# First-step flags taken from a list of eight, and diffusion products moved in between the logits tiles

## The edit

1. In the first step the flags no longer come from a pass over all tiles: the sum up to the eighth listed value is kept (`reach`), and the tie flag compares the number of listed values equal to `cut` with the number that may stay (`quota`). The second step keeps the pass (`flags_of_sums`).
2. In both steps, where `quota` is below one, which means that the upper end `cand` of the bracket was already met by the sum above it, `cut` becomes `cand`.
3. In the first step TensorE runs one product of the first diffusion group after each logits tile (bank 6) instead of all eleven after the last one. In the second step it makes `hT` times `U2`'s second weights for one tile after each logits tile, and ScalarE takes each such product after the exponentials of the tile; before, these eleven products ran and were taken during the second search.
4. During the second search ScalarE takes one product of the second group after every second tile, from the first bisection on.

```diff
-            def logits(s):
+            def logits(s, beside):
...
                     last.then_inc(s_logit, 1)
+                    beside(t)
 
+            def weighted_rows(u, t):
+
+                step_done(times_hT(bank(step_bank(), D, ROWS[t]), u[:, :, 1, :], t))
+
             def diffuse(u, w):
 
-                for t in range(T):
-                    step_done(times_hT(bank(step_bank(), D, ROWS[t]), u[:, :, 1, :], t))
                 pe.wait_ge(*step_freed(steps_made[0] - 1))
...
+            def first_product(dst, kd, c, k):
+                c0, cw = CHUNKS[c]
+                return nc.tensor.matmul(dst, h[0:ROWS[k], k, kd * P:(kd + 1) * P], adjT[0:ROWS[k], k, c0:c0 + cw],
+                                        start=(k == 0), stop=(k == T - 1))
+
+            def first_group(k):
+
+                last = first_product(bank(6), 0, 0, k)
+                if k == T - 1:
+                    step_done(last)
+
             project_qk(0, hT)
-            logits(0)
             pe.wait_ge(s_s_ready, 1)
+            logits(0, first_group)
             for kd in range(KD):
-                for c0, cw in CHUNKS:
-                    dst = bank(step_bank(), cw)
-                    for k in range(T):
-                        last = nc.tensor.matmul(dst, h[0:ROWS[k], k, kd * P:(kd + 1) * P],
-                                                adjT[0:ROWS[k], k, c0:c0 + cw], start=(k == 0), stop=(k == T - 1))
-                    step_done(last)
+                for c, (c0, cw) in enumerate(CHUNKS):
+                    if kd or c:
+                        dst = bank(step_bank(), cw)
+                        for k in range(T):
+                            last = first_product(dst, kd, c, k)
+                        step_done(last)
...
+            for t in range(T):
+                weighted_rows(u1, t)
             diffuse(u1, v)
...
-            logits(1)
+            logits(1, lambda t: weighted_rows(u2, t))
             diffuse(u2, v2)
...
-            def exps(s):
+            def exps(s, beside):
...
+                    beside(t)
...
-            exps(0)
+            exps(0, lambda t: None)
...
+            take_qk(1)
+            exps(1, take_cols)
+            halved_ratios(1)
+
-            cols_taken = 0
+            cols_taken = T
             for i in range(FAST[1]):
...
                     if n % 2:
-                        due = min(2 * (cols_taken // 2 + 1), T) if cols_taken < T else cols_taken + 1
-                        for n_col in range(cols_taken, min(due, 2 * T)):
-                            take_cols(n_col)
-                        cols_taken = min(due, 2 * T)
-            for n_col in range(cols_taken, 2 * T):
-                take_cols(n_col)
+                        if cols_taken < 2 * T:
+                            take_cols(cols_taken)
+                            cols_taken += 1
...
+                then(nc.vector.tensor_copy(reach, sum8[:, :, 7]))
                 wide = [P, T, 8]
...
                 then(nc.vector.tensor_tensor(quota, quota, cut_inv, ALU.mult))
+                then(nc.vector.scalar_tensor_tensor(out=good, in0=quota, scalar=1.0, in1=cand, op0=ALU.is_lt, op1=ALU.mult))
+                then(nc.vector.tensor_tensor(cut, cut, good, ALU.max))
+
+            def flag(part, held, limit, op):
+
+                link(nc.vector.memset(good, 0.0))
+                nc.vector.tensor_tensor(good[:, 0:TL], held[:, 0:TL], limit[:, 0:TL], op)
+                link(nc.vector.tensor_tensor(good[0:RL, TL:T], held[0:RL, TL:T], limit[0:RL, TL:T], op))
+                return nc.vector.reduce_max(flags[:, part:part + 1], good, AX_X)
+
+            def flags_of_list():
+
+                link(nc.vector.tensor_tensor(sum8, top8, cut.unsqueeze(2).broadcast_to([P, T, 8]), ALU.is_equal))
+                link(nc.vector.reduce_sum(equals, sum8, AX_X))
+                link(nc.vector.scalar_tensor_tensor(out=equals, in0=sum8[:, :, 7], scalar=float(N), in1=equals,
+                                                    op0=ALU.mult, op1=ALU.add))
+                link(nc.vector.tensor_scalar(above, goal, 1 - 1e-6, None, ALU.mult))
+                link(flag(0, reach, above, ALU.is_lt))
+                flag(1, equals, quota, ALU.is_ge).then_inc(s_flags, 1)
+
+            def flags_of_sums():
...
-                for t in range(T):
-                    r = ROWS[t]
-                    last = nc.vector.scalar_tensor_tensor(
-                        out=(junk, junk_a)[t % 2][0:r, :], in0=rows_b[0:r, t, :], scalar=cut[0:r, t:t + 1],
-                        in1=rows_b[0:r, t, :], op0=ALU.is_ge, op1=ALU.mult, accum_out=down_to[0:r, t:t + 1])
-                    link(last)
...
+                if s == 0:
+                    flags_of_list()
+                else:
+                    flags_of_sums()
```

More of the change, by code:

```diff
@@ L178, in graph_layers @@
         kept, kept_inv, above, cut, quota, down_to, cut_inv = (table(T) for _ in range(7))
+        reach, equals = table(T), table(T)
         top8, sum8 = (table(8 * T).rearrange("p (t s) -> p t s", t=T) for _ in range(2))
@@ L1064, in _ @@
                                      ACT.Copy).then_inc(s_step_taken, 1)
-            take_qk(1)
-            exps(1)
-            halved_ratios(1)
             def take_cols(n):
@@ L1377, in threshold @@
                 then(nc.vector.tensor_tensor(quota, quota, cut_inv, ALU.mult))
+                then(nc.vector.scalar_tensor_tensor(out=good, in0=quota, scalar=1.0, in1=cand, op0=ALU.is_lt, op1=ALU.mult))
[14 more added lines that the diff above has]
+            def flags_of_sums():
+                for t in range(T):
+                    r = ROWS[t]
+                    last = nc.vector.scalar_tensor_tensor(
+                        out=(junk, junk_a)[t % 2][0:r, :], in0=rows_b[0:r, t, :], scalar=cut[0:r, t:t + 1],
+                        in1=rows_b[0:r, t, :], op0=ALU.is_ge, op1=ALU.mult, accum_out=down_to[0:r, t:t + 1])
+                    link(last)
+                link(nc.vector.tensor_scalar(good, goal, 1 - 1e-6, None, ALU.mult))
+                link(nc.vector.tensor_tensor(good, down_to, good, ALU.is_lt))
+                link(nc.vector.reduce_max(flags[:, 0:1], good, AX_X))
+                link(nc.vector.tensor_tensor(good, goal, cut, ALU.add))
+                link(nc.vector.tensor_tensor(good, down_to, good, ALU.is_ge))
+                nc.vector.reduce_max(flags[:, 1:2], good, AX_X).then_inc(s_flags, 1)
             def search(s):
```

## The program it belongs to

```python
def _adj_from_feats(Xa, W1, W2, W3):
    Q = Xa @ W1
    K = Xa @ W3
    logits = Q @ W2 @ K.T / TAU
    idx = jnp.argsort(-logits, axis=1)
    vals = jnp.take_along_axis(logits, idx, axis=1)
    csum = jnp.cumsum(jax.nn.softmax(vals, axis=1), axis=1)
    k_i = jnp.sum(csum < P_NUC, axis=1) + 1          # P_NUC = 0.9
    ranks = jnp.arange(logits.shape[1])[None, :]
    keep_sorted = ranks < k_i[:, None]
    inv = jnp.argsort(idx, axis=1)
    keep = jnp.take_along_axis(keep_sorted, inv, axis=1)
    return jax.nn.softmax(jnp.where(keep, logits, -jnp.inf), axis=1)

S = S + eye(n)
Rf = S / S.sum(axis=1, keepdims=True)
Rb = S / S.sum(axis=0)[:, None]
Xf = Xb = Xa = X
Z = 0
for s in range(2):
    A = _adj_from_feats(Xa, W1, W2, W3)
    Xf, Xb, Xa = Rf @ Xf, Rb @ Xb, A @ Xa
    Z = Z + (Xf @ U1[s] + Xb @ U2[s] + Xa @ U3[s])
return layernorm(X + Z) * gamma + beta
```

## Where the time went without the edit

| | |
|---|---|
| median of 3 executions | 1847.43 us (1846.3 to 1847.45) |
| profiled execution, its own time | 1845.04 us |
| its span in the trace | 1843.2 us |
| mean granted TensorE clock | 0.909 of full speed |
| TensorE matmul busy | 1534.1 us (83%) |
| VectorE busy | 1219.0 us (66%) |
| ScalarE busy | 836.5 us (45%) |
| GpSimd busy | 167.4 us (9%) |

### One profiled run, no edit

How to read it: one execution, slowest core, us unless ns; L and a number is a source line. 1 busy time by engine, 2 the same in 40 slices (tenths; PEclk the granted TensorE clock), 3 DMA queues, 4 the chain that set the end, 5 groups by cost and what they waited for, 6 DMA issues and landing times.

```text
span 1843.2 us, 25060 instructions
## 1 busy us (share of the span) xinstructions
PE 1534.1 (83%) x10173; PEld 1171.1 (64%) x10173; DVE 1219.0 (66%) x1995; ACT 836.5 (45%) x1253; POOL 167.4 (9%) x133
## 2 busy tenths in 40 slices
PE   5979695589669006659999999999999999998998
PEld 5843384474247005547796877879687787966877
DVE  3676999891689998985646556564655656465571
ACT  4736650453688505645334443443444344344220
POOL 5950010001001001230000000000000000000001
PEclk9987898699579557879999999999999999999999
DMA  8530000000000600111525435252543615287000
GB/s 297 189 103 1 0 1 0 1 1 0 1 0 1 235 0 1 46 52 32 101 42 100 74 64 105 33 105 43 100 75 63 109 31 105 43 169 179 0 4 28
DMA packets 269380, 116.71 MB, mean 63 GB/s; under 512 B 248614, under 2 KB 260376, under 8 KB 268500
## 3 DMA queue, kind: packets, MB, share of 16 engines
q1 hardware_dynamic: 269268, 115.14, 27.3%
HBM read 36.39 MB, written 17.44 MB: 29 GB/s over the span
## 4 chain that ended last, share of the span: by engine, by line
PE 60%; DVE 21%; ACT 9%; issue 7%; DMA 1%; DVEq 0%; SPq 0%; POOL 0%; POOLq 0%; ACTq 0%
PE psum L709 27%; PE psum L775 17%; PE psum L540 8%; ACT psum L928 6%; PE psum L546 3%; DVE slot_b L1449 2%; DVE slot_p L1354 2%; DVE slot_p L1398 2%; DVE slot_k L1436 2%; DVE small L1357 2%; DVE slot_r L1434 2%; DVE slot_u L1434 2%; DMA slot_b<-in_adj 1%; PE psum L615 1%; PE psum L600 1%
## 5 line engine op out<-in xcount | busy, mean ns | idle before, releaser
L775 PE MATMUL psum<-slot_h,slot_p 128*128 128x256 f16 (+2 forms) x2904 | 330.5, 272 | 0.6 <-DVE slot_x L1573 0.6
L709 PE MATMUL psum<-slot_k,slot_v 128*128 128x512 f16 (+2 forms) x1584 | 318.0, 355 | 12.7 <-DVE slot_b L1564 6.9
L775 PEld LDWEIGHTS psum<-slot_h,slot_p 128*128 128x128 f16 (+2 forms) x2904 | 286.1, 99 | 35.3 <-DVE slot_x L1573 0.9
L709 PEld LDWEIGHTS psum<-slot_k,slot_v 128*128 128x128 f16 (+1 forms) x1584 | 156.6, 99 | 156.5 <-DVE slot_b L1564 8.2
L1124 ACT ACTIVATE psum<-psum,small 128x1354 f32<-128x1354 f32 (+1 forms) x88 | 119.9, 1362 | 271.4 <-DVE small L1549 271.4
L1316 DVE SCALAR_TENSOR_TENSOR slot_p<-slot_b,small 128x1354 f32<-128x1354 f32 x126 | 201.0, 1659 | 2.7 <-DVE small L1301 2.5
L928 ACT ACTIVATE psum<-slot_b,small 128x1354 f32<-128x1354 f32 (+1 forms) x122 | 168.1, 1378 | 36.1 <-DVEq L1311 36.1
L709 PE MATMUL psum<-slot_t,slot_b 128*128 128x170 f16 x2304 | 176.5, 238 | 2.5 <-DVE slot_t L1516 2.5
L709 PEld LDWEIGHTS psum<-slot_t,slot_b 128*128 128x128 f16 x2304 | 173.9, 98 | 3.2 <-DVE slot_t L1516 2.8
L1545 DVE CUSTOM_DVE_ANT_0 psum<-psum,slot_a 128x1354 f32<-128x1354 f32 (+1 forms) x88 | 138.2, 1571 | 37.1 <-PE psum L709 37.0
L517 POOL TENSOR_TENSOR slot_x<-slot_x,slot_p 128x256 f32<-128x256 f32 (+1 forms) x11 | 8.0, 728 | 1019.7 <-ACT slot_p L1181 1019.7
(11 more groups left out here) (219 smaller groups left out, 2635.2 us busy)
## 6 DMA issues: line engine op xcount, KB each, us to landing
bias<-slot_u SPq DMA_DIRECT2D x10, 677.0 KB, 3.6
slot_a<-bias SPq DMA_DIRECT2D x1, 6770.0 KB
slot_b<-adj_transposed SPq DMA_DIRECT2D x10, 677.0 KB, 5.0
slot_b<-in_adj SPq DMA_DIRECT2D x2, 2708.0 KB, 15.7
adj_transposed<-slot_a SPq DMA_DIRECT2D x2, 2560.0 KB
slot_w<-in_L_gnn_Wout SPq DMA_DIRECT2D x8, 256.0 KB, 3.1
adj_transposed<-slot_a SPq DMA_DIRECT2D x1, 1650.0 KB
slot_u<-in_L_gnn_U SPq DMA_DIRECT2D x6, 256.0 KB, 4.3
```

The costliest lines, as they stand in the source:

```text
L709: last = nc.tensor.matmul(dst, lhs(pl), rhs(pr), start=(first and n == 0 and m == 0), stop=(final and n == len(pieces) - 1 and m == len(PA ...
L775: last = nc.tensor.matmul(dst, pT2[n % 2][0:ROWS[k], part, k, 0:ROWS[i]], vw[0:ROWS[k], other, k, :], start=(part == HI and k == 0 and oth ...
```

## Expected

The prediction took VectorE to set the end of the first search. Its terms, 16 + 14 + 12 + 3 = 45 us, gave 1802 us, range 1788 to 1823; with ties marked, about 1816.

## On the chip

New time over old: 0.9744, so faster.

| | before | after |
|---|---|---|
| median | 1846.87 us (1842.74 to 1847.45) | 1798.26 us (1797.36 to 1799.17) |
| ratio | | 0.9744 (95% interval 0.9733 to 0.9756) |
| span of the profiled execution | 1843.2 us | 1795.9 us |

The kernel became 2.56% faster, by the ratio 47.3 us of 1846.87; the two spans differ by the same 47.3 us. The second layer can be cut at instructions that both traces have: the first logits matmul of a step, the first operation of a search (the goal), the first pass of the list, the first operation of the flags, the reduction that joins the flags, and VectorE's first pass for the attention product.

A forecast was written before the change was run, and what follows sets the result against it.

The forecast's parts named there:

- The flag pass: First search: VectorE's pass over eleven tiles, all on the path, becomes some fifteen small-table operations of 3 us; 16 us less.
- The tie flag: First step: a bound met by rounding, not true equal values, sets it; the new threshold makes it zero; chance 0.7.
- The worth of the marking: First step: 4.6 us of scan and marking from the first tile, 0.97 us in ten others; about 14 us, zero if true ties.
- The clock: Both logits stages: a product beside each tile keeps TensorE dense at full clock; 6 us a step, 12 in both.
- The searches: Second search: it loses copies from ScalarE, some 3 us less by estimate.
- The way to slower: Both logits stages stay at low clock, products cost 31 us in all, ties still marked: 1862 us; slower given 0.03.

## Looking back

### Why the prediction was right

It gave 1802 us in a range of 1788 to 1823, and the kernel took 1798.26 us. The outcome has three main causes: the flag pass over eleven tiles on VectorE is gone (16.2 us), the marking of ties in the first step is gone (19.2 us), and TensorE runs at full clock through both logits stages (10 us). A shorter second search adds 3 us.

**The flag pass, forecast 16 us.** It was placed wholly on the path, and it was. TensorE's diffusion products, estimated to be over by then, ended at 302.4 us, ahead of its start at 309.4. Until the joined flags the stretch shrank from 20.26 to 2.83 us, and three small operations for the sum and the new threshold cost 0.6 us. The prediction left out that they also run in the second step, 0.6 us there, which makes 16.2 us. With the pass alone kept in the first step the kernel took 1814.84 us, 17.5 us more than the changed kernel.

**The tie flag, given a chance of 0.7 to go.** The forecast was that the flag came from a row whose sum above the bracket had already reached the goal, and not from equal values, so that the new threshold would clear it. The two threshold operations change only rows whose `quota`, the number of values equal to the threshold that may stay, is below one; by the program that is a row whose sum above the bracket has reached the goal. With them taken out, the scans of 2.98 us came back and the kernel took 1815.18 us; with them in and the old flag pass kept, no scan ran in the first step. So it was rows of this kind that set the flag there. Why their bound was already met, by rounding of ScalarE's sums or of the bracket itself, was argued only; no run tells.

In the second step the same two operations do not clear the flag. The scans of all eleven tiles run there in both kernels; the first of them, before and after:

```profile
698.13 2.98 DVE L1434 TENSOR_TENSOR_SCAN slot_u<-small,slot_k 128x1354 f16<-128x1354 f32 x1 [4.94 <-ACT slot_k L1042]
```

```profile
650.68 2.98 DVE L1475 TENSOR_TENSOR_SCAN slot_u<-small,slot_k 128x1354 f16<-128x1354 f32 x1 [4.92 <-ACT slot_k L1060]
```

What sets the flag in the second step is open.

**The worth of the marking, forecast 14 us, measured 19.2.** This term was mis-sized. It took the first tile's scan and marking, 4.6 us, and for ten tiles the 0.97 us that TensorE was seen idle ahead of its transposes. Most of what it missed lies at the start. TensorE makes the transposes of two tiles before its first product, so two scans and markings, 9.2 us, stood ahead of that product. TensorE's rows there, before and then after:

```profile
342.00 2.61 PE L647 MATMUL psum<-ident,slot_b 128*128 128x128 f32 x11 [12.40 <-DVE slot_b L1449]
348.62 2.61 PE L647 MATMUL psum<-ident,slot_b 128*128 128x128 f32 x11 [4.00 <-DVE slot_b L1449]
351.02 6.15 PE L639 MATMUL psum<-slot_h,slot_p 128*128 128x256 f32 x22
```

```profile
315.66 4.33 PE L649 MATMUL psum<-ident,slot_b 128*128 128x128 f32 x22 [7.64 <-DVE slot_b L1490]
320.02 5.02 PE L641 MATMUL psum<-slot_h,slot_p 128*128 128x256 f32 x22
```

From VectorE's first pass to TensorE's first product 15.5 us passed before (335.48 to 351.02) and 6.0 after (314.03 to 320.02), 9.5 us less. The first product itself took 6.15 us before and 5.02 after, as its first part still ran below the full clock (0.80 granted from 351.2 to 357.0 us): another 1.1 us. The next round was equal.

The rest lies in seven rounds and not in ten. In six of them TensorE started a transposes-and-product round every 7.15 us before, as VectorE's scans did, and every 5.95 us after, 1.2 us less; the last was 1.25 us shorter. Together they are 8.4 us, against 9.7 forecast for ten. In one round the idle time understates the loss, 0.97 against 1.2 us, because rows of matmuls overlap (1.37 + 4.92 is 6.29 us, yet the round takes 5.95); the count of ten overstated it. So the first tiles cost 10.7 us where 4.6 were forecast. Without the marking the pace is TensorE's: VectorE waits 1.8 us for ScalarE in most tiles, and TensorE's rounds have no idle time between them.

**The clock, forecast 12 us, measured 10.** The forecast was that a product behind each logits tile keeps TensorE busy without pauses and so at the full clock; two tiles would then need 4.7 us and fit in 4.8. They took 4.79 us. The granted clock of the two stages rose from 0.57 and 0.60 to 1.00, and the stages from 34.2 and 33.2 us fell to 28.7. The forecast took all eleven tiles of a step to run at the half clock before, 6 us a step. But TensorE had entered both stages at full clock and made the first two tiles of the first step and the first three of the second at it, so the gains were 5.5 and 4.5 us. That this is the clock and not the moved work was shown with products that nobody reads: with every real product back in its old place and 22 useless ones beside the logits tiles the kernel took 1801.33 us, and without the useless ones 1811.55. Whether shorter products or other kinds of matmuls would do as well was not run. The Trainium skill's page "TensorE: Matmul & The Clock Gate", section "What's actually happening", has the throttled state as the default and activity as what releases it. The trace agrees: with six matmuls of 2.56 us a tile and a pause of 0.88 us after each pair the clock stayed at half, and with the pauses filled it was full.

**The searches, forecast 3 us.** The second one became 3.0 us shorter, as ScalarE now makes eleven copies among the exponentials instead; with the products and copies put back it took 142.2 us against 142.3 before and 139.4 in the changed kernel. The first was 0.9 us longer in this pair of traces, 107.7 us against 106.9, but the change does not lengthen it: in the two kernels that differ from the changed one only in how the flags are made it took 106.6 us.

The sum of 45 us against 47.3 measured thus rests on errors that partly cancel: 5 us too little for the marking, 2 too much for the clock, and the 0.9 us of the first search. That the total came so near is in part luck.

**The way to slower** had the half clock kept in both logits stages and the ties still marked, for 1862 us, a sum without the 3 us of the second search. Neither came about.

### What to carry to other kernels

A flag that starts a slow branch should be read in the trace before its branch is made faster: here the branch ran in the first step on account of rows whose quota was below one, and two operations on a table of 128 x 11, 0.4 us, took 19 us away. Where TensorE pauses briefly after each tile and the granted clock is half, independent work put into the pauses can be free or better than free, and useless work put there is a quick test of whether the clock is what the stage lacks. To price a wait that goes away, go through the start of the loop first: 9.5 of the 19.2 us stood ahead of the first product, since the program makes two tiles' transposes before it. For the tiles behind it, count the rounds that do wait (seven, not ten), and compare the period of a round with the one that the next engine can hold (1.2 us), and not the idle time beside one row (0.97 us).

### What the chip showed that was not expected

Work that nobody reads made the kernel faster by 10.2 us (1811.55 to 1801.33 us): about 1 us of product after each of 22 logits tiles was paid back by the clock, which went from 0.60 and 0.57 to 1.00. And the pauses were short: at the full clock TensorE worked for 2.78 us on two logits tiles and paused for 2.00 us, then ran at half (0.50 to 0.52 granted), and it stayed at half with pauses of 0.88 us in 5.9 us, and no longer one, for the whole rest of the stage.
